# Expert FFN of a token router: tiles of 256 rows of one expert in place of pairs of 128-row halves

**Profile.** How to read it: one execution, slowest core, us unless ns; L and a number is a source line. 1 busy time by engine, 2 the same in 40 slices (tenths; PEclk the granted TensorE clock), 3 DMA queues, 4 the chain that set the end, 5 groups by cost and what they waited for, 6 DMA issues and landing times. The chain is left out here.

```text
span 1366.0 us, 32435 instructions
## 1 busy us (share of the span) xinstructions
PE 1165.3 (85%) x8886; PEld 877.1 (64%) x8887; DVE 648.7 (47%) x2170; ACT 551.5 (40%) x1217; POOL 555.1 (41%) x608
## 2 busy tenths in 40 slices
PE   2999898799696897435999999999879999999996
PEld 1555598467696566104777777777667777777775
DVE  5677300665501776723455555555434444444443
ACT  1566411453112453203444444444344444444443
POOL 2566300432253776872333333333423333334333
PEclk9999855555555555557999999999979999999998
DMA  7674100553012235222222222222132222222220
GB/s 192 181 219 155 61 1 23 178 178 114 13 45 72 90 121 188 74 76 63 79 73 74 76 73 78 77 74 76 53 83 76 70 79 72 75 76 72 79 73 26
DMA packets 120178, 121.54 MB, mean 89 GB/s; under 512 B 23703, under 2 KB 93486, under 8 KB 120123
## 3 DMA queue, kind: packets, MB, share of 16 engines
q1 hardware_dynamic: 100508, 77.86, 20.5%
q0 software_dynamic: 14816, 34.63, 7.3%
q10 hardware_dynamic: 4800, 8.39, 1.6%
HBM read 75.98 MB, written 46.04 MB: 89 GB/s over the span
## 5 line engine op out<-in xcount | busy, mean ns | idle before, releaser
L999 DVE TENSOR_TENSOR AB<-AB 128x512 f16<-128x512 f32 x268 | 185.6, 692 | 329.1 <-ACT AB L660 329.1
L657 ACT ACTIVATE AB<-ps 128x512 f16<-128x512 f32 x268 | 160.1, 597 | 250.4 <-PE ps L1172 250.4
L1170 PE MATMUL ps<-B,PPb 128*128 128x128 f16 x1072 | 250.6, 235 | 0.6 <-issue 0.2
L1172 PE MATMUL ps<-B,PPb 128*128 128x128 f16 x1072 | 250.6, 235 | 0.0
L1187 PE MATMUL ps<-PPb,AB 128*128 x1072 | 250.0, 234 | 0.0
L1189 PE MATMUL ps<-PPb,AB 128*128 x1072 | 249.4, 234 | 0.0
L1171 PE MATMUL ps<-B,PPb 128*128 128x128 f16 x1072 | 243.7, 229 | 0.0
L1188 PE MATMUL ps<-PPb,AB 128*128 x1072 | 241.9, 227 | 0.0
L514 POOL DMA_INDIRECT row_dram<-B x134 | 131.2, 979 | 238.8 <-DVE B L1005 224.7
L514 POOL DMA_INDIRECT out<-B x134 | 131.0, 977 | 238.6 <-DVE B L1005 237.4
L660 ACT ACTIVATE AB<-ps 128x512 f32<-128x512 f32 x268 | 158.6, 592 | 0.0
(11 more groups left out here) (224 smaller groups left out, 1991.1 us busy)
## 6 DMA issues: line engine op xcount, KB each, us to landing
B<-row_dram SPq DMA_DIRECT2D x134, 132.0 KB
PPb<-in_L_conv_protein_pair SPq DMA_DIRECT2D x32, 512.0 KB, 4.7
B<-row_dram SPq DMA_DIRECT2D x134, 68.0 KB
rows<-in_x SPq DMA_DIRECT2D x32, 256.0 KB, 2.8
g_dram<-work ACTq DMA_DIRECT2D x32, 256.0 KB, 2.5
work<-g_dram SPq DMA_DIRECT2D x32, 256.0 KB, 2.8
ABT<-in_x SPq DMA_DIRECT2D x32, 256.0 KB, 3.0
row_dram<-B POOLq DMA_INDIRECT x134
```

Of the source, the lines that this page charges most:

```text
L657: act.activation(Hp[:, hs, 0, :], ps[HB[hs]][:, :], ACT.Gelu, scale=1.0 / SCALE)
L999: dve.tensor_tensor(Hp[:, hs, 1, :], Hf[:, b, :], Hp[:, hs, 0, :], ALU.subtract).then_inc(h_parts[b], 1)
L1170: pe.matmul(o, w(0, k), xt(0), start=True, stop=False)
L1172: i = pe.matmul(o, w(1, k), xt(0), start=False, stop=True)
```

**Timings so far.**

- median of 3 runs: 1366.45 us (1361.12 to 1412.84)
- profiled execution, its own time: 1367.87 us
- its span: 1366.0 us
- TensorE matmul busy: 1165.3 us (85%)
- TensorE weight load busy: 877.1 us (64%)
- VectorE busy: 648.7 us (47%)
- ScalarE busy: 551.5 us (40%)
- GpSimd busy: 555.1 us (41%)
- mean granted TensorE clock: 0.804

**Reference program.**

```python
def reference(x, ...):
    x = x + conv(_ln_c(x), ...)            # gated pair convolution, block1 + block2
    t = _to_tokens(x)                      # 16384 x 128
    return t + ffn(_ln_t(t), ...)

def ffn(x, Wr, br, ln_g, ln_b, W1, b1, W2, b2):      # 8 experts, D = 128, H = 512
    xt = x.reshape(N, D)
    top_p, top_idx = jax.lax.top_k(softmax(xt @ Wr + br), 2)
    weights = top_p / top_p.sum(axis=-1, keepdims=True)
    xn = layernorm(xt)
    xe = xn[None] * ln_g[:, None] + ln_b[:, None]
    h = gelu(einsum('end,edh->enh', xe, W1) + b1[:, None])
    y = einsum('enh,ehd->end', h, W2) + b2[:, None]
    sel = take_along_axis(transpose(y, (1, 0, 2)), top_idx[:, :, None], axis=1)
    return (weights[:, :, None] * sel).sum(axis=1)
```

**Change tried.** A tile is now 256 rows of one expert. The lists are padded to multiples of 256 rows, and a pass takes 70 tiles. `up` makes its two quarters of the hidden layer per PSUM bank with matmuls that move 256 columns; `down` still moves 128 columns per matmul and takes both halves in one stage behind both `up` stages. There is one row transfer per tile, which puts two neighbouring rows in each partition; TensorE loads 7 expert numbers per pass through the loop body and not 14. The order of VectorE's, ScalarE's and GpSimd's stages stays. The pads written ahead of the passes have 256 rows. The diff, cut to its core:

```diff
-CAP = N + P
-CT = CAP // P
 HALVES = 2
+TR = HALVES * P
+CAP = N + TR
+CT = CAP // TR
...
-CUT = -(-((N + (NE - 1) * (P - 1)) // P) // HALVES)
+CUT = (N + (NE - 1) * (TR - 1)) // TR
...
-            sp.wait_ge(s.pad_set, 2)
-            sp.dma_start(row_dram[NE * CAP:NE * CAP + P, :], pad[:, 0:ROW]).then_inc(s.pads_out, 16)
-            sp.dma_start(row2_dram[NE * CAP:NE * CAP + P, :], pad).then_inc(s.pads_out, 16)
+            sp.wait_ge(s.pad_set, 4)
+            pair = lambda rows_: rows_.rearrange("(p b) r -> p (b r)", b=HALVES)
+            sp.dma_start(pair(row_dram[NE * CAP:NE * CAP + TR, :]), pad).then_inc(s.pads_out, 16)
+            sp.dma_start(pair(row2_dram[NE * CAP:NE * CAP + TR, :]), pad2).then_inc(s.pads_out, 16)
...
-                for b in range(HALVES):
-                    first = sp.value_load(first_row[:, bass.ds(n, 1), b], min_val=0, max_val=NE * CT)
-                    sp.dma_start(Rw[:, u, b, 0:width], table[bass.ds(first * P, P), :]).then_inc(r_loaded[u], 16)
+                first = sp.value_load(first_row[:, bass.ds(n, 1)], min_val=0, max_val=NE * CT)
+                sp.dma_start(Rw[:, u, :, 0:width], table[bass.ds(first * TR, TR), :].rearrange("(p b) r -> p b r", b=HALVES)).then_inc(r_loaded[u], 16)
...
-            def gelus(n, u, b):
-                hs = 2 * (u % 2) + b
-                act.wait_ge(h_psum[b], n + 1)
+            def gelus(n, u, q):
+                hs = 2 * (u % 2) + q
+                act.wait_ge(h_psum[q], n + 1)
                 if not isinstance(n, int) or n >= 2:
-                    act.wait_ge(y_psum[b], n - 1)
+                    act.wait_ge(y_psum[1], n - 1)
...
-                    experts[:, bass.ds(n, RING + 1), :].rearrange("p n b -> p (n b)"), [mybir.EngineType.PE],
+                    experts[:, bass.ds(n, RING + 1)], [mybir.EngineType.PE],
...
-            def up(n, u, b):
+            def up(n, u, q):
...
-                    pe.wait_ge(h_full[b], n - 1)
-                w = lambda r, k: W1h[:, bass.ds(x_, 1), r, k * P:(k + 1) * P].rearrange("p a m -> p (a m)")
-                xt = lambda r: xTp[:, u % 2, r, b * P:(b + 1) * P]
+                    pe.wait_ge(h_full[q], n - 1)
+                for k in range(2):
+                    c = (2 * q + k) * P
+                    w = lambda r: W1h[:, bass.ds(x_, 1), r, c:c + P].rearrange("p a m -> p (a m)")
+                    o = ps[HB[hs]][:, k * TR:(k + 1) * TR]
+                    pe.matmul(o, w(0), xTp[:, u % 2, 0, :], start=True, stop=False)
+                    pe.matmul(o, w(0), xTp[:, u % 2, 1, :], start=False, stop=False)
+                    i = pe.matmul(o, w(1), xTp[:, u % 2, 0, :], start=False, stop=True)
+                i.then_inc(h_psum[q], 1)
+
+            def down(n, u):
+
+                x_ = chosen[(u + 3) % RING]
+                for b in range(HALVES):
+                    if not isinstance(n, int) or n >= 1:
+                        pe.wait_ge(y_done[b], n)
+                    pe.matmul(ps[4 + b][:, 0:D], allone[:, :], b23[:, bass.ds(x_ * D, D)], start=True, stop=False)
                 for k in range(HC):
-                    o = ps[HB[hs]][:, k * P:(k + 1) * P]
-                    pe.matmul(o, w(0, k), xt(0), start=True, stop=False)
-                    pe.matmul(o, w(0, k), xt(1), start=False, stop=False)
-                    i = pe.matmul(o, w(1, k), xt(0), start=False, stop=True)
-                i.then_inc(h_psum[b], 1)
-
-            def down(n, u, b):
-
-                hs = 2 * (u % 2) + b
-                x_ = chosen[(u + 3) % RING * HALVES + b]
-                pe.wait_ge(h_parts[b], n + 1)
-                if not isinstance(n, int) or n >= 1:
-                    pe.wait_ge(y_done[b], n)
-                o = ps[4 + b][:, 0:D]
-                w = lambda r, k: W2h[:, bass.ds(x_, 1), r, k, :].rearrange("p a d -> p (a d)")
-                hk = lambda r, k: Hp[:, hs, r, k * P:(k + 1) * P]
-                pe.matmul(o, allone[:, :], b23[:, bass.ds(x_ * D, D)], start=True, stop=False)
-                for k in range(HC):
-                    pe.matmul(o, hk(0, k), w(0, k), start=False, stop=False)
-                    pe.matmul(o, hk(1, k), w(0, k), start=False, stop=False)
-                    i = pe.matmul(o, hk(0, k), w(1, k), start=False, stop=(k == HC - 1))
-                i.then_inc(y_psum[b], 1)
-
-            def part(f, b):
-                return lambda n, u, second: f(n, u, b)
-
-            two_lists(pe, [(1, xT), (2, part(up, 0)), (3, part(down, 0)), (2, part(up, 1)), (3, part(down, 1))], 2, before=load_experts)
+                    if k % 2 == 0:
+                        pe.wait_ge(h_parts[k // 2], n + 1)
+                    hs = 2 * (u % 2) + k // 2
+                    w = lambda r: W2h[:, bass.ds(x_, 1), r, k, :].rearrange("p a d -> p (a d)")
+                    hk = lambda r, b: Hp[:, hs, r, k % 2 * TR + b * P:k % 2 * TR + (b + 1) * P]
+                    for b in range(HALVES):
+                        pe.matmul(ps[4 + b][:, 0:D], hk(0, b), w(0), start=False, stop=False)
+                        pe.matmul(ps[4 + b][:, 0:D], hk(1, b), w(0), start=False, stop=False)
+                    for b in range(HALVES):
+                        i = pe.matmul(ps[4 + b][:, 0:D], hk(0, b), w(1), start=False, stop=(k == HC - 1))
+                        if k == HC - 1:
+                            i.then_inc(y_psum[b], 1)
+
+            two_lists(pe, [(1, xT), (2, lambda n, u, second: up(n, u, 0)), (2, lambda n, u, second: up(n, u, 1)),
+                           (3, lambda n, u, second: down(n, u))], 2, before=load_experts)
```

More of the change, by code:

```diff
@@ L197, in build @@
         meanw = sb("meanw", [P, P])
-        pad = work[:, 2048:2048 + ROW2]
+        pad, pad2 = work[:, 2048:2048 + HALVES * ROW], work[:, 2320:2320 + HALVES * ROW2]
         tokid = sb("tokid", [P, IC, NC], i32)
-        tau = sb("tau", [P, HALVES])
-        taui = work[:, 5608:5608 + HALVES].bitcast(i32)
+        tau = sb("tau", [P, 1])
+        taui = work[:, 5608:5609].bitcast(i32)
         nti = work[:, 0:2 * NG].bitcast(i32).rearrange("p (v g) -> p v g", v=2)
         ntf = work[:, 64:64 + 3 * NG].rearrange("p (v g) -> p v g", v=3)
-        below = work[:, 128:128 + HALVES * NG].rearrange("p (b g) -> p b g", b=HALVES)
-        ends_below = work[:, 192:192 + HALVES * NG].rearrange("p (b g) -> p b g", b=HALVES)
-        NQ = HALVES * LISTS
+        below, ends_below = work[:, 128:128 + NG], work[:, 192:192 + NG]
+        NQ = LISTS
         group, passed, Q = work[:, 256:256 + NQ], work[:, 264:264 + NQ], work[:, 272:272 + 2 * NQ]
@@ L209, in build @@
         TAIL, FSTEPS = 25, 15
-        first_row = work[0:1, 1024:1024 + HALVES * TILES].bitcast(i32).rearrange("p (n b) -> p n b", b=HALVES)
+        first_row = work[0:1, 1024:1024 + TILES].bitcast(i32)
         EFRONT = 3
         EROWS = TILES + EFRONT + RING
-        experts = work[0:1, 1408:1408 + HALVES * EROWS].bitcast(i32).rearrange("p (n b) -> p n b", b=HALVES)
+        experts = work[0:1, 1408:1408 + EROWS].bitcast(i32)
         class Choice:
@@ L281, in build @@
         fw_loaded = sem("fw_loaded")
-        h_psum, h_full, h_parts, y_psum, y_done = ([sem(f"{name}{b}") for b in range(HALVES)]
-                                                   for name in ("h_psum", "h_full", "h_parts", "y_psum", "y_done"))
+        h_psum, h_full, h_parts = ([sem(f"{name}{q}") for q in range(2)] for name in ("h_psum", "h_full", "h_parts"))
+        y_psum, y_done = ([sem(f"{name}{b}") for b in range(HALVES)] for name in ("y_psum", "y_done"))
         r_loaded = [sem(f"r_loaded{u}") for u in range(RING)]
@@ L368, in _ @@
             sp.dma_start(b2s, b2.rearrange("(o e) d -> o (e d)", o=1)).then_inc(fw_loaded, 16)
-            sp.wait_ge(s.pad_set, 2)
-            sp.dma_start(row_dram[NE * CAP:NE * CAP + P, :], pad[:, 0:ROW]).then_inc(s.pads_out, 16)
-            sp.dma_start(row2_dram[NE * CAP:NE * CAP + P, :], pad).then_inc(s.pads_out, 16)
+            sp.wait_ge(s.pad_set, 4)
+            pair = lambda rows_: rows_.rearrange("(p b) r -> p (b r)", b=HALVES)
+            sp.dma_start(pair(row_dram[NE * CAP:NE * CAP + TR, :]), pad).then_inc(s.pads_out, 16)
+            sp.dma_start(pair(row2_dram[NE * CAP:NE * CAP + TR, :]), pad2).then_inc(s.pads_out, 16)
             sp.wait_ge(s.cnt_done, 1)
-            for table, width, g0 in ((row_dram, ROW, 0), (row2_dram, ROW2, NE)):
+            for table, blank, g0 in ((row_dram, pad, 0), (row2_dram, pad2, NE)):
                 for q in range(0, NE, 4):
@@ L378, in _ @@
                     for k in range(4):
-                        sp.dma_start(table[bass.ds(counts[k] + (q + k) * CAP, P), :], pad[:, 0:width]).then_inc(s.pads_out, 16)
+                        sp.dma_start(pair(table[bass.ds(counts[k] + (q + k) * CAP, TR), :]), blank).then_inc(s.pads_out, 16)
             sp.wait_ge(s.f_step, FSTEPS)
@@ L412, in _ @@
             pool.iota(IGi[:, :], pattern=[[0, LISTS], [1, NE]], base=0, channel_multiplier=0).then_inc(s.p_setup, 1)
```

(65 more changed lines are left out.)

**Effect.** The kernel now needs 17.1% less time.

| | before | after |
|---|---|---|
| median of 10 runs each | 1384.01 us | 1169.03 us |
| lowest and highest | 1361.12, 1412.84 us | 1131.47, 1187.05 us |
| profiled execution, its own time | 1367.87 us | 1142.59 us |
| its span | 1366.0 us | 1140.8 us |

The ratio of after to before is 0.8285, with a 95% interval of 0.8198 to 0.8372; between the two profiled executions it is 225 us less. Some executions, before and after alike, lie 2 to 5% above the fastest of their kernel; the medians hold them, while the ratio and every time given from here on are of the others (after, 1131 to 1143 us). The forecast was 1284 us, 1258 to 1322: the direction was right, and the gain is 2.7 times the 82 us foretold.

The account below looks back on a forecast made before the run. The prediction took TensorE to bound the passes. From 1366 us it took 84 for shorter tiles and 8 for loop stops, and added 2 for pads and 8 for waits: 1284 us, 1258 to 1322 in eight cases of ten.

Parts of the forecast that it names:

- TensorE's stream bounds the passes: Second pass: TensorE busy 92.7 of a hundred microseconds, VectorE, ScalarE and GpSimd under 50 each.
- the two kernels' numbers of tiles: Both passes together: 134 tiles before the change, 140 after, six more.
- a matmul of 256 columns takes 0.107 us at full clock: Up stages: wide matmuls need 0.107 us each with weight loads hidden, 12 of them 1.28 us per tile.
- up's saving: Up stages: 1.28 us instead of 2.0, and two switches of about 0.1 us go; 0.92 us less per tile.
- the reading of the 0.083 us: 128-column matmuls at full clock: 0.083 us each is not the column time, which would be about 0.053.
- down's 26 matmuls at their price: Down stage: its 26 matmuls per tile keep their price, so no saving is counted there.
- The term for half clock: Passes: the tenth of the time at half clock gains nothing, cutting 0.92 us per tile to about 0.83.
- The stops at the top of the loop body: TensorE stops 22 times for 2.0 us, 44 us in all; half the registers to load saves some 8 us.
- The longer writes of the pads: Pad writes get longer and cost some 2 us.
- The new waits: End of tile: both mixes come there, a low-part subtraction between, and down waits; up to 10 us, 8 in the sum.

**Why the prediction was wrong: the pace was set by address instructions, not by columns or weight loads.**

The main cause of the fall from 1368 to 1143 us is that half of the instructions that set weight addresses went away. Before the change each tile's two halves had an expert register each, and TensorE's program set a weight address from a register 34 times per tile; its sequencer, and not its array, set the pace: three matmuls of 128 columns with two address instructions started in 0.25 us, 0.11 to 0.12 us for each address instruction by the starts of the weight loads. With one expert per 256-row tile the two halves share the addresses, 17 per tile. The sequencer then keeps ahead and the array sets the pace: 0.056 us for 128 columns, 0.109 us for 256. A tile fell from 5.05 to 2.99 us. Two runs show it from both sides. The kernel before, with both halves reading their expert from one register and nothing else changed, took 1136.44 us beside 1376 to 1382 us without that edit, as the kernel after does (1131 to 1143 us). The kernel after, with a register of its own for each half, the same 256-row tiles and half-by-half matmuls of 128 columns, took 1424.49 us beside the same 1376 to 1382 us. Half-by-half matmuls are not what cost it: with down half by half and one register the kernel after took 1127.68 us.

Point by point:

- That TensorE's stream bounds the passes was right, and so were the two kernels' numbers of tiles. The other engines were busy for under half of the time before.
- That a matmul of 256 columns takes 0.107 us at full clock was right: 0.109 us, and both up stages 1.31 us for 1.28 foretold. So up's saving came out at its forecast size, but not for the forecast reason, as the 1.34 us for matmuls of 128 columns in the next point shows.
- The step that failed is the reading of the 0.083 us. The forecast saw rightly that this was not the column time, since half the clock cost only 28%. It then took it for a fixed price of a narrow matmul with its weight load, and kept "down's 26 matmuls at their price". Down fell from about 2.5 us per tile to 1.45 us, 1.1 us that the sum didn't hold. With constant weight addresses the kernel before started matmuls of 128 columns 0.056 us apart, each with its own weight load, and took 1103.68 to 1119.71 us. And up cut back to 128 columns, with the shared addresses kept, took 1.34 us where it took 1.31: the wide matmuls themselves gave 0.03 us per tile there.
- The term for half clock was mis-sized. The forecast let a tenth of the time at half clock gain nothing, 0.09 us per tile. Before, a tile that spent 3.4 us at half clock (0.107 us per matmul) took 5.08 us, transpose to transpose, as against 5.05 at full clock. Its rows, then the granted clock over it, 0.66:

```profile
1044.66 0.43 PE L1147 MATMUL ps<-ident,B 128*128 128x128 f32 x2 [1.95 <-issue]
...
1048.71 0.22 PE L1187 MATMUL ps<-PPb,AB 128*128 x1
...
1048.88 0.22 PE L1187 MATMUL ps<-PPb,AB 128*128 x1
...
1049.74 0.41 PE L1147 MATMUL ps<-ident,B 128*128 128x128 f32 x2
...
1044.66:1049.74 5.08, 5.04 (x53) 4.69 (x53) 1.38 (x3) 2.35 (x5) 1.14 (x2) 0.66 0.19 56
```

Behind the half clock a group started 0.17 us after the last and not 0.25: the sequencer had won a lead meanwhile, so its stream hardly noticed the half clock. After, the granted clock was 1.00 in the second pass from 900 to 1100 us, where it had been 0.95 before (1000 to 1100 us).
- The stops at the top of the loop body went from 44 to 34 us, 10 for the 8 foretold. The reason given, half the registers to load, is not borne out: with all 14 registers loaded but the addresses shared, the kernel before had stops of 20 us in all, fewer than the 34 us with 7. What sets their length was not separated.
- The longer writes of the pads, 2 us in the sum, cost nothing that is seen: the passes began at 624.99 us and not at 625.68. The new waits were counted at up to 10 us, 8 in the sum. Down's wait for the mixes cost 2.0 us. Another wait appeared that the forecast didn't name: with tiles of 3 us VectorE waits 43 times for row loads, 66 us in all, 20 of them ahead of the first tile, where it had waited 25 us before the change too; the first pass runs at 3.62 us per tile and the second at 3.40, 15 us on 70 tiles. That these waits make that difference was not tested. Two row transfers per tile in place of one left the time at 1141.08 us.

The sum with the measured terms, each tile with its share of the stops and waits: 134 tiles that are 1.86 us shorter (5.37 to 3.51, both passes' mean) give 249 us, six more tiles at 3.51 us take back 21, and 228 us are left, beside 224 us between the two traces' passes. The forecast had 4.52 us for a tile; the 1.01 us missed, on 140 tiles, are the 141 us between its 1284 us and the 1143 us of the profiled execution.

The Trainium skill, "TensorE: Matmul & The Clock Gate", section "Back-to-back issue gap", gives a sustained 81 ns per matmul at 128 columns for a stream of weight loads and matmuls. By it the 0.083 us would have been the array's price; the runs with constant or shared addresses measured 0.056 us with a weight load for each matmul, and the measurement decides. The same section's formula for the gap of a single matmul at full clock, columns over 2.4 GHz plus 2.5 ns, gives 56 and 109 ns, and the traces agree with both, 0.056 and 0.109 us.

The Trainium skill, "Advanced Engine Details and Errata", section "Sequencer Loop", says that engine instructions are pushed into a queue and control instructions are run by the sequencer's own code. The runs agree with this: in the kernel after with down half by half, down's first groups, behind up's wide matmuls, started 0.17 and 0.19 us apart in spite of two address instructions each, and the next 0.28 us.

**What to carry to other kernels.**

Where matmuls start further apart than their columns explain, and slow down by less than the clock does when it is halved, look at the program between them before you price columns or weight loads: here it was the instructions that set addresses from registers. Let matmuls that use the same expert read it from the same register. They need not stand next to each other: a half's matmuls in a row, with the other half's behind them, had the same time. What the new tiling is worth is that it makes this sharing correct; the two lines that shared the register in the old tiling gave the same time, but second halves of another expert then get the wrong weights. And when a stream is bound by its sequencer, any count of equal matmuls (here down's) is bound by it too, so that the price found in one stage has to be explained before it is kept in another.

**What the runs showed of the hardware.**

- An address instruction costs TensorE's sequencer about 0.12 us: two per 0.25 us group of three matmuls, and 0.11 to 0.12 us from one weight load's start to the next where one stands between, 0.02 us where none does. 34 per tile gave tiles of 4.84 to 5.05 us; 17 gave 2.99 us with 40 matmuls to a tile and 3.20 us with 52. None gave 3.24 us on average in the second pass with its stops (1603 matmuls of 52 to a tile in 100 us), beside 3.36 in the kernel after (2380 of 40 to a tile, 900 to 1100 us).
- The compiler keeps such an address: a second use of the same register and offset within a tile's stages, 13 matmuls later in down half by half and 25 later in the kernel before with one register, had no instruction of its own.
- A weight load of 128 by 128 for every matmul was hidden entirely at 0.056 us per matmul (1601 loads beside 1603 matmuls in 100 us).
- In this sequencer-bound stream the group of three took 0.32 us at half clock and 0.25 at full clock, and a tile with 3.4 us at half clock took 5.08 us beside 5.05.
